# Attention scores as two fp32r parts in the two row halves of TensorE, instead of three bf16 parts over all rows

## What was changed

q and k are split into two fp32r parts (high and low) instead of three bf16 parts. Three products of parts make 48 rows per head; with the maximum's two parts and constant rows one head fits into 64 rows. An even head lies in rows 0 to 63 of the array and an odd one from row 64 on, and their matmuls are issued in turn, the even head's into bank 0 of the score tile and the odd head's into bank 1. The number of score matmuls and their columns stay the same. In layer 1's short path four heads are computed in every second slot. The parts travel as 4-byte words; the high part is written to DRAM twice, so that each stack piece is read by one transfer of 112 rows (q) and one of 96 rows (k) in place of three. VectorE makes the low part directly, so the middle part's copy on ScalarE, the second subtraction on GpSimd and the tile `rest` go. Some small operations move to other slots (the row turn `bcR`, the result's store, the first shift transpose and the input's high part in layer 1), and constant rows are set by DMA at the start. The core of the diff:

```diff
-PARTS = 6 * DH
-MASKED = PARTS + 1
-ROWS = MASKED + 3
+FIRST_ROW, FIRST_SHIFT, FIRST_PART, END_SHIFT = 2, 14, 16, 114
+PARTS_END = END_SHIFT - 2
+Q_PARTS, Q_ROWS, K_ROWS = FIRST_PART - FIRST_ROW, END_SHIFT - FIRST_ROW, 6 * DH
+HEAD_ROWS = ((slice(0, 64), slice(64, END_SHIFT)), (slice(0, 64), slice(64, END_SHIFT + 1)))
+MASK_AT = (0, END_SHIFT)
+PAIRS = 8
 SLOTS = 8
 UNITS = 16
...
-        stack = [sb(f"stack{i}", [P, 2, H, T], BF16) for i in range(2)]
+        stack = [sb(f"stack{i}", [P, 2, PAIRS, T], F32R) for i in range(2)]
...
-        rest = sb("rest", [P, FC, T], F32)
-        qp = sb("qp", [P, 3, FC, T], BF16)
-        kp = sb("kp", [P, 3, FC, T], BF16)
+        qp = sb("qp", [P, 2, FC, T], F32R)
+        kp = sb("kp", [P, 2, FC, T], F32R)
...
-        scr = [nc.dram_tensor(f"scr{i}", (2, 6 * DH, 8 * T), BF16, kind="Internal").ap() for i in range(2)]
+        scr = [nc.dram_tensor(f"scr{i}", (Q_ROWS + K_ROWS, PAIRS * T), F32, kind="Internal").ap() for i in range(2)]
...
-            def write_parts(par, row, parts, written):
+            def write_high(par, parts, first, stride, written):
+
                 for c in range(FC):
-                    dst = bass.AP(scr[par].tensor, (6 * DH * c + row) * 8 * T,
-                                  [[T, P], [DH * 8 * T, 3], [1, T]])
-                    sp.dma_start(dst, parts[:, :, c, :]).then_inc(written, 16)
+                    sp.dma_start(bass.AP(scr[par].tensor, (first + stride * c) * PAIRS * T,
+                                         [[T, P], [DH * PAIRS * T, 2], [1, T]]),
+                                 parts[:, 0, c, :].bitcast(F32)[:, None, :].to_broadcast([P, 2, T])).then_inc(written, 16)
+
+            def write_low(par, parts, first, stride, written):
+
+                sp.dma_start(bass.AP(scr[par].tensor, first * PAIRS * T, [[T, P], [stride * PAIRS * T, 2], [1, T]]),
+                             parts[:, 1, :, :].bitcast(F32)).then_inc(written, 16)
 
             def read_stack(par, piece):
 
-                half_, first, heads = HEADS[piece]
-                row = 0
-                for parts in (3, 2, 1):
-                    k = DH * parts
-                    src = bass.AP(scr[par].tensor, half_ * 6 * DH * 8 * T + first * T,
-                                  [[8 * T, k], [(6 * DH - k) * 8 * T, 2], [1, heads * T]])
-                    h0 = 8 * half_ + first
-                    dst = stack[par][row:row + k, :, h0:h0 + heads, :]
-                    sp.dma_start(dst.rearrange("r o h t -> r o (h t)"), src).then_inc(stack_loaded[piece], 16)
-                    row += k
+                first, pairs = PIECES[piece]
+                line = PAIRS * T
+                sp.dma_start(qst[par][FIRST_ROW:END_SHIFT, first:first + pairs, :].rearrange("r i t -> r (i t)")
+                             .bitcast(F32),
+                             bass.AP(scr[par].tensor, first * T, [[line, Q_ROWS], [1, pairs * T]]))\
+                  .then_inc(stack_loaded[piece], 16)
+                sp.dma_start(kst[par][FIRST_PART:PARTS_END, first:first + pairs, :].rearrange("r i t -> r (i t)")
+                             .bitcast(F32),
+                             bass.AP(scr[par].tensor, Q_ROWS * line + first * T, [[line, K_ROWS], [1, pairs * T]]))\
+                  .then_inc(stack_loaded[piece], 16)
...
-                    sp.dma_start(qst[par if half_ else 1 - par][MASKED:ROWS, 8 * half_:8 * half_ + 8, :],
-                                 nT).then_inc(shift_loaded[half_], 16)
+                    for c, first in enumerate((FIRST_SHIFT, PARTS_END)):
+                        sp.dma_start(qst[par if half_ else 1 - par][first:first + 2, 4 * half_:4 * half_ + 4, :]
+                                     .bitcast(F32), rows[8 * c:8 * c + 8, :].bitcast(F32)).then_inc(shift_loaded[half_], 16)
...
             def scores_for_max(st, g):
                 n, par = st.n(1), 1 - st.par
+                layer = st.L["B1"]
+                short = layer == 1 and not st.full
+                if short and g % 2:
+                    return
...
+                after(pe, s1_free, UNITS * n + 2 * g)
+                if short:
+
+
+                    for i in range(2):
+                        for qh in range(TC):
+                            for c, r in enumerate(HEAD_ROWS[1]):
+                                at = P * (2 * i + qh)
+                                last = mm(s1ps[c][:, at:at + P], qst[par][r, g + i, P * qh:P * (qh + 1)],
+                                          kst[par][r, g + i, P:T], start=True, stop=True, skip_group_check=True)
+                                if i == 1 and qh == TC - 1:
+                                    last.then_inc(s1_full, 2)
                     return
...
                 for qh in range(TC):
-                    u = 2 * g + qh
-                    after(pe, s1_free, UNITS * n + u - 1)
-                    bank = s1ps[u % 2]
-                    if st.L["B1"] == 1:
-                        mm(bank[:, :].rearrange("p (h t) -> p h t", h=2), identb[:, :],
-                           msk[:, qh, :][:, None, :].to_broadcast([P, 2, T]),
-                           start=True, stop=False, skip_group_check=True)
-                    for i in range(2):
-                        h = 2 * g + i
-                        last = mm(bank[:, T * i:T * (i + 1)], qst[par][0:PARTS, h, P * qh:P * (qh + 1)],
-                                  kst[par][0:PARTS, h, :], start=st.L["B1"] == 0, stop=True,
-                                  skip_group_check=True)
-                    last.then_inc(s1_full, 1)
+                    for c, r in enumerate(HEAD_ROWS[layer]):
+                        last = mm(s1ps[c][:, T * qh:T * (qh + 1)], qst[par][r, g, P * qh:P * (qh + 1)],
+                                  kst[par][r, g, :], start=layer == 0, stop=True, skip_group_check=True)
+                        if qh == TC - 1:
+                            last.then_inc(s1_full, 1)
 
             def scores(st, g):
                 n, par = st.n(0), st.par
+                layer = st.L["B2"]
+                short = layer == 1 and not st.full
+                if short and g % 2:
+                    return
...
+                after(pe, exp_done, UNITS * n + 2 * g)
+                if short:
+                    for i in range(2):
+                        for c, r in enumerate(HEAD_ROWS[1]):
+                            last = mm(s2ps[c][:, T * i:T * (i + 1)], kst[par][r, g + i, P:T], qst[par][r, g + i, :],
+                                      start=True, stop=True, skip_group_check=True)
+                            if i == 1:
+                                last.then_inc(s2_full, 2)
+                    return
...
-                    for i in range(2):
-                        h = 2 * g + i
-                        last = mm(bank[:, T * i:T * (i + 1)], kst[par][0:ROWS, h, P * kh:P * (kh + 1)],
-                                  qst[par][0:ROWS, h, :], start=not add_mask, stop=True,
-                                  skip_group_check=True)
-                    last.then_inc(s2_full, 2 if short else 1)
+                for kh in range(TC):
+                    for c, r in enumerate(HEAD_ROWS[layer]):
+                        last = mm(s2ps[c][:, T * kh:T * (kh + 1)], kst[par][r, g, P * kh:P * (kh + 1)],
+                                  qst[par][r, g, :], start=layer == 0, stop=True, skip_group_check=True)
+                        if kh == TC - 1:
+                            last.then_inc(s2_full, 1)
...
             def maxima(st, g):
                 n = st.n(1)
-                if not st.full:
-                    after(dve, s1_full, UNITS * n + 2 * g + 2)
-                    v.tensor_reduce(nmax[:, g // 4, :, 2 * (g % 4):2 * (g % 4) + 2],
-                                    s1ps[g % 2][:, :].rearrange("p (q h t) -> p q h t", q=2, h=2), AX_X,
-                                    ALU.max, negate=True).then_inc(s1_free, 2)
+                short = st.L["B1"] == 1 and not st.full
+                if short and g % 2:
                     return
-                for qh in range(TC):
-                    u = 2 * g + qh
-                    after(dve, s1_full, UNITS * n + u + 1)
-                    v.tensor_reduce(nmax[:, g // 4, qh, 2 * (g % 4):2 * (g % 4) + 2],
-                                    s1ps[u % 2][:, :].rearrange("p (h t) -> p h t", h=2), AX_X, ALU.max,
-                                    negate=True).then_inc(s1_free, 1)
+                for c in range(2):
+                    if short:
+                        after(dve, s1_full, UNITS * n + 2 * g + 2 * c + 2)
+                        v.tensor_reduce(nmax[:, g // 4, :, c, g % 4:g % 4 + 2].rearrange("p q i -> p i q"),
+                                        s1ps[c][:, :].rearrange("p (i q t) -> p i q t", i=2, q=2), AX_X,
+                                        ALU.max, negate=True).then_inc(s1_free, 2)
+                    else:
+                        after(dve, s1_full, UNITS * n + 2 * g + c + 1)
```

(153 more changed lines are left out.)

160 lines of the change are left out of this document (58 added, 102 removed).

## The computation

```python
# layer 0, conditioned by t
x = x + _attention(_tc_rmsnorm(x, t, g1w, g1b, b1w, b1b), Wq, Wk, Wv, Wo)
x = x + _swiglu(_tc_rmsnorm(x, t, g2w, g2b, b2w, b2b), gate_w, hid_w, out_w)   # 256 -> 1024 -> 256
# layer 1, the residual is added outside
scores = jnp.einsum('bhsd,bhtd->bhst', q, k) * scale
scores = jnp.where(mask, -jnp.inf, scores)      # one mask row for all queries
out = softmax(scores) @ v;  out = out @ Wo.T
xn = out / rms(out) * rms_scale
x = x + xn * (1.0 + sc[:, None, :]) + shift[:, None, :]
```

## Where the time went without the edit

| measure | value |
|---|---|
| time, median of 3 runs | 939.35 us (938.66 to 940.41) |
| profiled execution | 935.35 us, span 933.5 us |
| TensorE matmul (PE) busy | 864.2 us, 93% |
| weight load (PEld) busy | 721.6 us, 77% |
| VectorE (DVE) / ScalarE (ACT) / GpSimd (POOL) busy | 64% / 56% / 44% |
| granted TensorE clock, mean | 0.983 |
| DMA | 95.49 MB, mean 102 GB/s |

### One profiled run, no edit

One profiled execution on the slowest core, in us unless ns is written; L12 is line 12 of the kernel. 1 busy time (PEld: TensorE's weight loads), 2 busy tenths in 40 slices (PEclk: granted clock), 3 DMA queues, 4 the chain that ended last, 5 costly groups with the idle time before them and its releaser, 6 DMA issues. The chain is left out here.

```text
span 933.5 us, 24088 instructions
## 1 busy us (share of the span) xinstructions
PE 864.2 (93%) x7882; PEld 721.6 (77%) x7882; DVE 597.9 (64%) x1259; ACT 521.9 (56%) x1110; POOL 413.5 (44%) x625
## 2 busy tenths in 40 slices
PE   7688899999999999999999999999998898998974
PEld 4455688888888988888888888888887767676742
DVE  3766566566666675666756666546556777778762
ACT  2356646546555565565654655545545666666653
POOL 2764344443444434434443453543533454545422
PEclk9789999999999999999999999999999999999999
DMA  5764424322233233322342224223324766767631
GB/s 168 196 162 115 109 70 91 93 69 64 77 89 76 68 74 83 91 58 68 74 103 72 47 81 94 58 69 82 69 70 108 169 175 170 182 167 182 168 93 37
DMA packets 93775, 95.49 MB, mean 102 GB/s; under 512 B 8240, under 2 KB 74576, under 8 KB 93712
## 3 DMA queue, kind: packets, MB, share of 16 engines
q1 hardware_dynamic: 93712, 94.69, 41.0%
HBM read 64.50 MB, written 29.36 MB: 101 GB/s over the span
## 5 line engine op out<-in xcount | busy, mean ns | idle before, releaser
L1224 ACT ACTIVATE E<-s2ps 128x512 f32<-128x512 f32 x384 | 214.2, 596 | 177.9 <-PE s2ps L680 119.4
L999 DVE TENSOR_REDUCE nmax<-s1ps 128x2 f32<-128x512 f32 x256 | 163.7, 682 | 30.1 <-PE s1ps L657 29.9
L1114 DVE SCALAR_TENSOR_TENSOR th<-th,work 128x256 f32<-128x256 f32 x128 | 53.7, 420 | 161.3 <-ACT th L1242 161.3
L588 PE MATMUL work<-xch,Gh 128*128 128x256 f32 x512 | 152.3, 297 | 0.2
L1547 POOL TENSOR_TENSOR hl<-hf,hh 128x256 fp32r<-128x256 f32 x128 | 97.2, 759 | 110.7 <-PE acc L590 66.7
L589 PE MATMUL work<-xcl,Gh 128*128 128x256 f32 x512 | 144.9, 283 | 0.0
L590 PE MATMUL work<-xch,Gl 128*128 128x256 f32 x512 | 144.7, 283 | 0.0
L680 PE MATMUL s2ps<-stack 100*128 100x256 bf16 x768 | 127.5, 274 | 13.0 <-DMA stack<-rows 10.4
L588 PEld LDWEIGHTS work<-xch,Gh 128*128 128x128 f32 x512 | 97.5, 191 | 8.9 <-issue 7.1
L696 PE MATMUL pvps<-E,vaug 128*17 128x256 f32 x1536 | 95.6, 382 | 2.8 <-ACT E L1224 2.2
L589 PEld LDWEIGHTS work<-xcl,Gh 128*128 128x128 f32 x512 | 97.9, 191 | 0.0
(11 more groups left out here) (149 smaller groups left out, 2052.5 us busy)
## 6 DMA issues: line engine op xcount, KB each, us to landing
scr<-qp SPq DMA_DIRECT2D x64, 192.0 KB, 2.3
scr<-kp SPq DMA_DIRECT2D x64, 192.0 KB, 2.3
stack<-scr SPq DMA_DIRECT2D x64, 192.0 KB, 3.1
stack<-scr SPq DMA_DIRECT2D x96, 128.0 KB, 3.3
stack<-scr SPq DMA_DIRECT2D x32, 384.0 KB, 4.5
stack<-scr SPq DMA_DIRECT2D x32, 256.0 KB, 5.2
xt<-x_rows SPq DMA_DIRECT2D x16, 256.0 KB, 4.5
X<-xT SPq DMA_DIRECT2D x16, 256.0 KB, 4.6
```

Source lines behind the costliest of these rows:

```text
L588: mm(out, lh, rh, start=first, stop=False, skip_group_check=True)
L999: v.tensor_reduce(nmax[:, g // 4, qh, 2 * (g % 4):2 * (g % 4) + 2], s1ps[u % 2][:, :].rearrange("p (h t) -> p h t", h=2), AX_X, ALU.max, n ...
L1114: v.scalar_tensor_tensor(th[:, i % 2, :], th[:, i % 2, :], 1.0, bank[:, 0:T], ALU.add, ALU.mult).then_inc(silu_ready, 1)
L1224: a.activation(E[:, exp_slot(st.L["B2"], st.full, g, kh), :], s2ps[g % 2 if short else u % 2][:, :], ACT.Exp, scale=SCORE_SCALE).then_inc( ...
```

## On the chip

The kernel now needs 1.3% more time.

The changed kernel takes 951.5 us (median of 4 runs, 949.68 to 954.43), against 939.69 us for the kernel before in the same session: 1.0129 times as long, 95% interval 1.0101 to 1.0158. It is slower; the forecast was faster. The profiled execution took 950.90 us, with a span of 949.1 us. TensorE's granted clock is 0.954 on average, 0.983 before.

A forecast was written before the change was run, and what follows sets the result against it. TensorE was taken to set the pace in layer 0 (busy 98.91 of 100 us). About 2.1 us a step, 34 us in 16 steps, plus 2 us for layer 1 gave 904 us, range 878 to 945.

The forecast's parts named there:

- the gain that was to pay for everything: Layer 0 scores, two at once: about 3.5 us saved a step, about 2.1 us after layout changes, 34 us in 16 steps.
- That the halves overlap: Layer 0 score pairs overlap fully in the split array, saving about half of a step's 7.2 us, 3.5 us.
- The feared rival: Scores: halves don't overlap, each costs about 0.12 us, 0.5 us more a step plus switches, about 966 us; slower had chance 0.17.
- The price of a change of layout: Entering and leaving the split array in layer 0's eight slots: 16 changes of up to 0.1 us, 0.8 to 1.6 us a step.
- Layer 1 gained nothing, not 2 us: Layer 1: 128-column matmuls already short, DRAM path loses two operations of the split; 2 us gained in all.
- The doubled writes: Layer 1's path by DRAM: the written parts double in bytes while the DMA share is 0.75; counted within the 2 us gained.

## Looking back

### Why the forecast was wrong

The main cause: the gain that was to pay for everything, two scores at once in layer 0, is real and is nearly all spent on changing the array's layout, so that a step of layer 0 falls by only 0.5 us (38.21 to 37.70) where 2.1 were forecast. Layer 0 was to give 34 us in 16 steps; in the traces it gives 4.4, as only eleven steps show the 0.5 us and the first step and the change of layers take a part back. This is read from the transposes of the normalised output, which come once per item, here called the second transposes: those of the first item, 0, come 10.0 us late, those of item 18, the third of layer 1, 5.6. So some 30 us of the 47 between the forecast of 904 us and the measured 951.5 are lost in layer 0. The start and the end, which the forecast left out, lose about 10 and 9 us more. In the profiled executions the changed kernel ends 15.6 us later (949.1 against 933.5), by the medians 11.8 us (951.5 against 939.69): the profiled execution of the kernel before is 4 us shorter than its median, so the parts add up to a little more than the medians differ.

**That the halves overlap was right.** With no change of layout between them, a pair of first-pass scores starts at 410.32 us and the next pair, of the second pass, at 410.44: 0.12 us for two. Before, four scores took 0.45 us. The feared rival, that the halves don't overlap because 4-byte weight loads go one after the other, did not happen.

**The price of a change of layout was mis-sized; this is the term that failed.** The forecast read 0.1 us from the way into the values, took sixteen changes a step at up to 0.1, 0.8 to 1.6 us in all, and had 2.1 us a step left. A change costs about 0.19 us: the last matmul ahead of it takes 0.21 instead of 0.12, and the first behind it, whose weight load could not be hidden, some 0.10 more. That is 0.38 for the way in and out, up to 3.0 us for the eight slots of a step, against the 3.4 us that the overlap gives. Only the first half of the price can be seen between the last score and the first value; the other half is in the next pair's start. The Trainium skill, page "TensorEngine Tiling (Array Packing)", section Tiling Modes, says that changing the tiling mode drains TensorE. The trace agrees: the first weight load of a new layout starts 0.21 us after the start of the last matmul of the old one, not with it. A kernel with the up projection put between the two score groups of three slots showed the same 0.38 us for each further way in and out; its step grew by 3.2 us, of which 1.1 are these and most of the rest new waits, so it shows the price in its starts and not by its time.

**The step adds up.** Summed from start to start over six steps, the 64 scores of a step fell from 7.15 to 5.75 us, where 32 pairs at 0.12 would take 3.8. So of the 3.4 us that the overlap gives, 2.0 are spent inside the score groups. The matmuls just ahead of the scores and just behind them rose by 0.7, which is the rest of the ways in and out, and the transposes of the maxima, now f32, by 0.2 (0.42 to 0.62). Together that leaves the 0.5 us. The ways cost 2.7 us and not 3.0, in part because one of them was there before: from the last value to the first score it took 0.31 us in both kernels.

**Layer 1 gained nothing, not 2 us.** Pairs of 128 columns take nearly as long as pairs of 256: they start 0.11 us apart, as their weight loads do, against 0.12. Eight first-pass scores took 0.49 us, 0.061 each, against 0.057 before. From item 18 to item 28 a step took 15.36 us, against 15.29 before. The doubled writes did no visible harm: the DMA share was 0.72 where it was 0.75.

**The start was left out.** The sixteen transfers of constant rows take 14.2 us of SyncE's queue ahead of the second item's rows, which are issued at 22.63 us instead of 14.74, and VectorE waits 7.2 us for them. With these transfers moved behind that load the kernel took 945.56 us, 1.0054 times the one before, and the second transposes of the first item came 4.3 us earlier, at 91.24 us; in a second kernel with the same start they came at 92.79, and in four with the transfers in front at 93.2 to 95.8. The rest of the lateness, 5.7 us by the first reading, is not settled. With idle matmuls that raised the clock from 50 to 60 us to full these transposes came at 93.66 us, and with the first-pass scores of each head waiting for their own PSUM bank alone at 92.38. Neither brought them earlier, but the idle matmuls take time of their own, the clock was at half (0.50) in that stretch when the scores waited for single banks, and the two were not tried together. So the low clock and the waits between TensorE and VectorE both stand as candidates.

**The end was left out too.** From item 28's second transposes to the end the changed kernel takes 61.8 us, the kernel before 52.5. The granted clock is 0.76 and 0.63 in the last stretches, that is, at the lower level, 1.2 GHz, for much of them; before it was 1.00 and 0.84. With idle matmuls in the last three steps and the constants moved, the clock was 1.00 and the same way took 57.3 us. So about half of this loss is the clock. Why it falls the runs don't settle: two kernels that differ in the first steps alone had 0.74 and 0.56 in these stretches, and 0.91 and 0.87. For a part of the other half the trace has a candidate. The change moved the row turn of the result three slots later in the step, and with it the addition behind it on GpSimd. In the changed kernel this addition (939.12 us, 1.26 us long) now runs just ahead of the last item's inverse root, also on GpSimd, whose input was ready at 938.6 and which starts at 940.34; before, it had run at 922.58 and the root started at once, at 925.90. That is up to 1.7 us, on the chain of work that ended last. It was not tried by itself, and the remaining 3 us are open.

With the constants moved and the idle matmuls at the end the kernel took 943.94 us, still 1.0036 times the one before.

### What to carry to other kernels

Packing two small matmuls into the array pays by the run, not by the pair: count the ways in and out of the layout at about 0.38 us for both, and gather enough pairs between them. Here four pairs saved about 0.42 us and one way in and out cost up to 0.38. When a change needs set-up transfers, see which load of the pipeline's start stands behind them in the queue, and put the granted clock of the last steps beside that of before.

### What the runs showed of the hardware

- Going between full-height and half-height fp32r matmuls cost about 0.19 us a change: 0.09 at the last matmul ahead, 0.10 at the first behind. Pairs of half-height matmuls of 256 columns with no change between them started 0.12 us apart.
- A half-height fp32r matmul pair of 128 columns costs nearly as much as one of 256: such pairs started 0.11 us apart, as their weight loads did.
- The clock of the last 50 us differed between kernels that are alike there: 0.76 and 0.63 in two stretches of the changed kernel, 0.91 and 0.87 where only the first steps had been changed. A gain of a few us can be that alone: 61.8 us from item 28 to the end in the one, 57.5 in the other.
- A higher clock isn't always time saved: with idle matmuls that brought the clock from 50 to 60 us from 0.56 to 1.00, the first item's second transposes came at 93.66 us, against 91.24 and 92.79 in two kernels without them.
